# Second attention: the tiles of VectorE are taken 62 tiles ahead of the stream instead of 50, with three pairs of result buffers instead of two

## The diff under test

Three numbers change: the lead of the side tiles, the number of pairs of result buffers `exs` (and with it which sums VectorE waits for before it writes one), and a last side tile is left to ScalarE if their number is odd. The places of the copies of the sums are worked out anew by the same rule.

```diff
-        AHEAD = 50
+        AHEAD = 62
...
             side_at[unit] = tile
             tile, unit = tile + PERIOD, unit + 4
+        if len(side_at) % 2:
+            side_at.popitem()
...
-        exs = sb(b8, "exs", [P, 2, 2, TB])
+        exs = sb(b8, "exs", [P, 3, 2, TB])
...
-                                moving = exs[:, i // 2 % 2, i % 2, :]
+                                moving = exs[:, i // 2 % 3, i % 2, :]
...
-                    y, e = part[:, p % 2, :, :], exs[:, p % 2, :, :]
+                    y, e = part[:, p % 2, :, :], exs[:, p % 3, :, :]
...
-                    if p >= 2:
-                        dve.wait_ge(S("summed1"), sum_of(SIDE[2 * p - 3]) + 1)
+                    if p >= 3:
+                        dve.wait_ge(S("summed1"), sum_of(SIDE[2 * p - 5]) + 1)
```

## What the kernel has to compute

```python
q = (x @ wq + bq).reshape(B, Sq, H, D).transpose(0, 2, 1, 3)
k = (y @ wk + bk).reshape(B, -1, H, D).transpose(0, 2, 1, 3)
v = (y @ wv + bv).reshape(B, -1, H, D).transpose(0, 2, 1, 3)
scores = jnp.einsum('bhqd,bhkd->bhqk', q, k) / jnp.sqrt(jnp.asarray(D, x.dtype))
attn = jax.nn.softmax(scores, axis=-1)
out = jnp.einsum('bhqk,bhkd->bhqd', attn, v)
```

## Where the time went without the edit

| | |
|---|---|
| time, median of 3 runs | 1813.9 us (1811.06 to 1815.56) |
| profiled execution, time | 1812.67 us |
| profiled execution, span | 1810.9 us |
| second attention's stream in the span | about 934 to 1640 us |
| stretch 1400 to 1500 us: busy PE, DVE, ACT | 97.39, 82.10, 98.62 us |
| granted TensorE clock in that stretch | 1.00 |

### Profiler output for the unedited kernel

One profiled execution on the slowest core, in us unless ns is written; L12 is line 12 of the kernel. 1 busy time (PEld: TensorE's weight loads), 2 busy tenths in 40 slices (PEclk: granted clock), 3 DMA queues, 4 the chain that ended last, 5 costly groups with the idle time before them and its releaser, 6 DMA issues. The chain is left out here.

```text
span 1810.9 us, 23368 instructions
## 1 busy us (share of the span) xinstructions
PE 1539.2 (85%) x8229; PEld 594.5 (33%) x8229; DVE 1387.8 (77%) x2868; ACT 1337.8 (74%) x1365; POOL 156.4 (9%) x153
## 2 busy tenths in 40 slices
PE   5689788888888985585679999999999999995896
PEld 3464254544544544543211111111111111113343
DVE  7767999999999998574248888877878888783334
ACT  5737778887888776312259999999999999993432
POOL 3750111111111111010000000000000000000000
PEclk8869899999999997688669999999999999997998
DMA  4440869769779697361000002200320000003200
GB/s 114 126 132 0 162 140 214 169 152 232 158 175 201 148 228 196 84 187 45 5 18 1 1 1 40 38 1 1 39 39 1 1 1 1 1 1 100 94 0 12
DMA packets 70420, 147.64 MB, mean 82 GB/s; under 512 B 22122, under 2 KB 40771, under 8 KB 69371
## 3 DMA queue, kind: packets, MB, share of 16 engines
q0 software_dynamic: 13616, 75.73, 20.9%
q1 hardware_dynamic: 56250, 69.50, 13.8%
q10 hardware_dynamic: 432, 0.85, 0.1%
HBM read 56.82 MB, written 14.02 MB: 39 GB/s over the span
## 5 line engine op out<-in xcount | busy, mean ns | idle before, releaser
L2043 ACT ACTIVATE ex<-ps 128x2048 f32<-128x2048 f32 x460 | 686.4, 1567 | 19.6 <-PE ps L1971 12.1
L2017 PE MATMUL ps<-ex,V 128*9 128x512 f32 x2976 | 420.1, 598 | 14.7 <-DVE exs L2096 11.7
L853 PE MATMUL ps<-K,qst 128*128 128x512 f32 (+1 forms) x832 | 390.0, 599 | 31.7 <-ACT srow L923 21.1
L1054 DVE MAX8 cand<-srow 128x8 f32<-128x200 f32 (+1 forms) x1024 | 319.3, 360 | 8.7 <-ACT srow L923 8.6
L1971 PE MATMUL ps<-Q,K 52*128 52x512 bf16 x1632 | 300.2, 385 | 20.6 <-ACT ex L2043 13.8
L1014 DVE SCALAR_TENSOR_TENSOR both<-srow,top,both 128x1536 f32<-128x1536 f32 (+1 forms) x128 | 239.5, 1871 | 21.2 <-ACT both L940 21.0
L923 ACT COPY srow<-ps 128x1024 f32<-128x1024 f32 (+1 forms) x224 | 205.1, 924 | 42.8 <-PE ps L853 41.9
L940 ACT ACTIVATE both<-srow,shift 128x1536 f32<-128x1536 f32 (+1 forms) x128 | 209.5, 1639 | 23.9 <-DMA both<-both 22.5
L853 PEld LDWEIGHTS ps<-K,qst 128*128 128x128 f32 x832 | 149.3, 196 | 166.4 <-issue 114.9
L1971 PEld LDWEIGHTS ps<-Q,K 52*128 52x128 bf16 x1632 | 60.7, 94 | 411.2 <-ACT ex L2043 332.4
L2053 DVE TENSOR_SCALAR part<-ps 128x512 f32<-128x512 f32 x112 | 77.4, 691 | 134.4 <-PE ps L1971 68.4
(11 more groups left out here) (342 smaller groups left out, 1590.6 us busy)
## 6 DMA issues: line engine op xcount, KB each, us to landing
both<-both POOLq DMA_DIRECT2D x69, 768.0 KB, 8.8
v_ring<-v_rows SPq DMA_DIRECT2D x84, 256.0 KB, 6.0
both<-both POOLq DMA_DIRECT2D x23, 898.0 KB, 13.1
K<-k_parts SPq DMA_DIRECT2D x48, 204.0 KB
k_parts<-kl SPq DMA_DIRECT2D x12, 384.0 KB, 2.6
shares<-share_rows SPq DMA_DIRECT2D x8, 512.0 KB, 8.5
V<-v_rows SPq DMA_DIRECT2D x4, 900.0 KB, 5.9
v_rows<-v1g SPq DMA_DIRECT2D x12, 288.0 KB, 3.7
```

The source lines that it names most:

```text
L853: last = M.matmul(ps[:, BANK_OF[item] + b, 0:c1 - c0], qst[:, h, :], K0[:, c0:c1], start=True, stop=True)
L1054: last = V.max(eight, srow[:, n % SLOTS, c0:c1])
L2017: last = M.matmul(out, V1[:, quad % 2, g, VW * j:VW * j + VW], moving, start=g == 0, stop=False, tile_position=(0, 32 * j))
L2043: C.activation(ex1[:, s:s + n, :], ps[:, b:b + n, :], ACT.Exp)\
```

## Expected

The prediction took ScalarE's 12.1 us of idle time in the second attention as the bound: about 8 us go, less 0.8 us for two more tiles, net 7 us, so 1807.0 us, between 1802.5 and 1811.5.

## Timing with the edit

Change in run time: -1.2%.

The kernel takes 1792.5 us (median, 1787.2 to 1796.5) against 1812.9 us before (1811.1 to 1816.7): ratio 0.9884, 95% interval 0.9863 to 0.9905, so 20.4 us less. The profiled execution took 1796.51 us, its span is 1794.7 us.

The account below looks back on a forecast made before the run.

Parts of the forecast that it names:

- The waits for the chain go, as VectorE gets 12 tiles more, about 5.8 us: Second attention: tiles taken 62 ahead give VectorE about 5.8 us, against TensorE waits of 1.8 us at most.
- ScalarE sets the pace, and its listed idle time, 12.1 us, bounds the gain; about 8 go: Second attention: only ScalarE's idle time, 12.1 us in 23 waits for score matmuls, can be won; about 8 us go.
- the 2 to 3 us that were put to them: Ends of the passes, where the sums are copied out: 2 to 3 us of ScalarE's 12.1 us idle time.
- the rival that gave the gaps to the pass ends: Gaps mostly at pass ends, where VectorE's copy waits for TensorE; about 2 us less 0.8, 1812.7 us; no separate chance.
- The lead moves when a side tile is taken, and nothing else: Side tiles of the second attention: unstated assumption that the longer lead only gives every pair 12 tiles more; no size.
- With two pairs of buffers the chain would be held up; the third pair keeps that off: VectorE's result buffers: two pairs would be read late enough to delay the chain, a third prevents it; no size.
- Two more tiles for ScalarE cost 0.8 us: 112 side tiles become 110, so ScalarE takes two more at 422 ns each, 0.8 us.

## Review

### Why the prediction was wrong

The forecast was 7 us less, 1807.0 us, in a range from 1802.5 to 1811.5; the kernel took 1792.5 us, 20.4 less. The direction and one of two causes were right; the bound on the gain was wrong, and the second cause was not seen.

The main cause of the outcome is double, and both halves took time off TensorE. VectorE's chain, its ten instructions on a pair of side tiles, was ready too late for TensorE; with tiles taken 62 ahead it is early. And the lead changed which tiles share a unit: a unit whose four scores lie three and one on the two row halves of TensorE's array (an uneven unit) needs three steps instead of two, 213 ns more, and there were 87 of these before and 28 after. The halves are about equal. With the lead put back to 50 and only the uneven units brought from 87 to 29, the kernel took 1802.4 us, 0.9924 of the time before, and the stream of the second attention 693.7 us instead of 706.0. With lead 62 and 87 uneven units it took 1799.6 us, 0.9931 of the time before, and the stream 694.5. Both together are the change: 684.3 us of stream. So the uneven units are worth 10 to 12 us and the lead 9 to 12, whichever comes first. The lead's share includes two side tiles fewer and new places of two copies of the sums, which no run takes apart from it.

The half that comes from the uneven units is luck: nothing in the change aims at it. By the code's lists a lead of 48 would have 22 uneven units and one of 68 would have 138.

- **The waits for the chain go, as VectorE gets 12 tiles more, about 5.8 us.** Right. TensorE's waits for the last step of the chain, 11.7 us in 13, are gone, and with the uneven units held at 87 the lead alone shortened the stream by 11.5 us. The value matmuls began within 65 ns of the chain's end at 38 of 56 pairs before, and begin 5.6 us behind it in the median after.
- **ScalarE sets the pace, and its listed idle time, 12.1 us, bounds the gain; about 8 go.** This step failed. The listed waits fell by only 5.2 us, to 6.9; of what is left 5.7 us lie at the ends of seven passes, not the 2 to 3 us that were put to them, so the rival that gave the gaps to the pass ends was right on about half of them. But the stream shrank by 21.7, as it followed TensorE's time nearly one for one: 12.7 us less score work alone made it 12.3 us shorter, and 11.7 us of waits for the chain taken away alone made it 11.5 shorter. ScalarE had room that isn't idle time, since its instructions overlap. They did not start as the one before ended: before, 293 of 459 started earlier than that, and the one behind an exponential of three tiles started 1453 ns after it in the median, against 1331 ns after the change. So the exponential's group shrank by 10.9 us of busy time while one exponential grew from 1567 to 1611 ns. The row on the page before had 19.6 us of idle time, not 12.1, and its mean times its count, 720.8 us, against 686.4 us busy showed that the exponentials overlap.
- **The lead moves when a side tile is taken, and nothing else.** Unsaid, and wrong; this term was left out of the sum. The lead also decides which tiles share a unit, and so whether four scores need two steps of TensorE's array or three. The timeline of the kernel before held the sign, four scores in 0.82 us in some units and 0.60 in others. TensorE was busy 97% of a steady stretch there, and work taken from it reached the stream: with the uneven units alone put right the scores were busy 287.5 us instead of 300.2, and the stream was 12.3 us shorter. The Trainium skill, "TensorE: Matmul & The Clock Gate", section "Part 3: Packing small matmuls — row/col tiling", says that matmuls on different row groups of the array run at the same time; the trace agrees, with 0.60 us for two and two and 0.82 for three and one.
- **With two pairs of buffers the chain would be held up; the third pair keeps that off.** Wrong: lead 62 with two pairs took 1789.7 us, its stream 684.4 against 684.3 with three.
- **Two more tiles for ScalarE cost 0.8 us.** No run separates this; the net gains above contain it.

### What to carry to other kernels

When two engines are both busy for 97% and more, idle time is no bound on what can be won: ask which engine's time the stage follows, and compare an engine's instructions times their mean with its busy time, and its pace over equal stretches of work. A constant that shifts which items are grouped changes the cost of a group as well as the time at which it runs; look for batches of the same count with two durations, and test grouping and timing apart, each held fixed while the other moves.

### What the runs showed of the hardware

- TensorE didn't need scores of the two row halves to be issued in turn. Of 56 units issued as half 0, 0, 1, 1, in 55 the four started at 0, 5 to 8, 225 to 228 and 231 to 235 ns, hardly other than units issued 0, 1, 0, 1 (0, 3, 226 and 229, medians); one started at 0, 212, 215 and 428. The kernel took 1793.6 us. The Trainium skill, "TensorE: Matmul & The Clock Gate", section "Part 3: Packing small matmuls — row/col tiling", says that matmuls start in the order of the program. The starts of the 55 don't fit that, if two of one half can't share a step (an uneven unit takes 442 ns from first to last start); which start belongs to which half the trace doesn't name.
- ScalarE overlapped its instructions by more when TensorE's scores came earlier, 65.6 us over 460 exponentials against 34.4 before. That is 143 ns each on average, against 75. The Trainium skill, "ScalarE: Activation LUTs", section "What ACT_TABLE_LOAD costs", says that activations back to back overlap by about 93 ns; here the mean over the stream is below that before and above it after, and the measurement decides.
- One wait for the chain cost more than its length. Before, TensorE stood 1.78 us until 1204.22, and from 1205 to 1208 us its granted clock is 0.50, the lower of its two levels (1.2 and 2.4 GHz). In that stretch four scores of an uneven unit took 1.46 us and eight value matmuls 1.74, against 0.82 and 1.05 elsewhere. With only the uneven units changed the clock fell at the same place; with lead 62 it is 1.00 from 1195 to 1210 us.
